# Turning the expert sums of the second feed-forward layer in pairs, with new order tables

## The chip, the cores and the metric

The kernel runs on the 8 cores of one Trainium2 chip. Each core has five engines: TensorE (PE, with its weight loads as PEld), VectorE (DVE), ScalarE (ACT), GpSimd (POOL) and SyncE (SP). The metric is the device time in microseconds of the slowest core. The four sequences of 512 tokens are shared out so that two cores work on one sequence; each stores 256 rows of the result.

## What is computed

The reference, cut to what matters:

```
x = x + 0.5 * L0_ffn(layernorm(x))     # 8 experts of width 176, top 2, gated by silu
x = x + L0_attn(layernorm(x))          # gated linear attention (a scan)
x = x + 0.5 * L0_ffn(layernorm(x))
x = x + 0.5 * L1_ffn(layernorm(x))     # 8 experts of width 512, top 2
x = x + L1_attn(layernorm(x))          # spiking attention, 16 heads
x = x + 0.5 * L1_ffn(layernorm(x))

L1_ffn: probs = softmax(x @ gate_w + gate_b); the top 2, normalised, give comb
        h = silu(x @ w1[e] + b1[e]);  y[e] = h @ w2[e] + b2[e]
        out = sum over e of comb[:, e] * y[e]
```

All experts are computed for all tokens; the gates of those not picked are zero.

## The kernel before

Tokens are worked on in chunks of 256 rows (two tiles of 128, T = 2). Before the spiking attention both chunks of the sequence are done on each core, after it only the core's own one. So the second layer's experts run in three calls: `up1.0`, `up1.1` before the attention and `up1.2` after it (and likewise `down1`, `sum1`). A call has 8 experts and 16 groups g of 256 hidden units, two groups an expert.

One expert group goes through these steps. `up1` makes the hidden values on TensorE (six 256-column matmuls in split precision: high by high, low by high, high by low). `up1` on ScalarE applies silu. VectorE casts the group to its high part (`h_hi`), and the low part (`h_lo`) is made by VectorE for even groups and by GpSimd for most odd ones (LOW_POOL). `down1` on TensorE multiplies by the second matrix into bank Y1. After two groups, `sum1` on ScalarE writes y with bias and a factor of 0.25 into `y_buf` (two buffers). `sum1` on TensorE transposes y into a half of the bank called SPREAD, token tile by token tile. `sum1` on VectorE multiplies by the gates and adds to x, one instruction for each of two tiles. The eighth expert of calls 1 and 2 is done with fp32 matmuls that give rows at once, so it needs no transposes; `last1` adds its bias.

The order of the work of each engine is written out by hand in tables of words such as `down1.2:5-7` (part, call, steps). Each engine walks its table; semaphores tie the engines. `m_y` counts the copied y's, `m_turn` the turned experts, `m_x` the VectorE sums (two an expert). Step `sum1.j:e` of TensorE waits for every earlier sum on VectorE (`need(pe, m_x, T * X)`), because all use the same half of SPREAD, and for y of expert e. ScalarE's y of expert X waits until expert X - 2 is turned; `down1` of expert X on TensorE waits until y of X - 2 is copied.

Some steps on TensorE are fillers: `idle.n:k` and `keep_busy` run matmuls on `idle_rows`, whose result nobody reads. `idle.2:4` has five of them and waits for the last scaled spikes (`scaled 1`). Around the attention the parts are `fire` (spikes: bias, square, scaled, spikes on VectorE), `norm` (statistics, power on GpSimd, normalised rows, transposes), `look` (the attention products on TensorE: 0 bias, 1 early keys and values, 2 and 5 turned queries, 3, 4 late parts, 6 near positions, 7 out, 8 and 9 the output projection). `out.0:0-6` on GpSimd prepares the output projection, which `look.0:0` waits for. `split0` and `split1` cut weights into high and low parts.

Of the kernel before, what the change touches and what calls it, by code (L numbers as in the profile page):

```python
# [32 lines left out]
E = 8  # L33
# [131 lines left out]
def in_order(text):  # L165
# [13 lines left out]
    idle.5:0-3 norm.0:0 idle.5:4-5 route.0:0 up0.0:0-1 idle.5:6-7 up0.0:2-3 route.0:1 norm.1:0 up0.0:4-5 idle.5:8  # L179
    spread0.0:0 route.1:0 up0.0:6-7 down0.0:0-1 up0.0:8 turn.0:0 route.1:1 up0.0:9-10 down0.0:2 up0.1:0 down0.0:3  # L180
    up0.1:1 down0.0:4 up0.1:2 spread0.1:0 down0.0:5 up0.1:3 idle.5:9 up0.1:4 idle.5:10-11 up0.1:5 turn.0:1 down0.1:0
    up0.1:6 norm.2:0 up0.1:7 scan.0:0-1 down0.1:1 scan.0:2 up0.1:8 scan.0:3-4 up0.1:9 scan.0:5-6 up0.1:10 scan.0:7
    down0.1:2-5 scan.0:8-11 idle.0:0 norm.3:0 scan.0:12 idle.6:0 scan.0:13 scan.1:0-1 scan.0:14 scan.1:2-3 scan.0:15
    scan.1:4-5 idle.0:1 scan.0:16 scan.1:6 idle.6:1 idle.0:2 scan.0:17 scan.1:7-8 idle.6:2 idle.0:3 idle.6:3
    scan.1:9-11 norm.4:0 idle.0:4 idle.6:4 scan.1:12-13 up0.2:0 route.2:0 scan.1:14 up0.2:1-2 scan.1:15 up0.2:3
    idle.0:5 up0.2:4 scan.1:16 idle.6:5 up0.2:5 route.2:1 scan.1:17 up0.2:6 idle.0:6 up0.2:7 idle.6:6 up0.2:8 idle.0:7
    idle.6:7 idle.0:8 idle.6:8-9 spread0.2:0 norm.5:0 up0.2:9-10 route.3:0 down0.2:0 up0.3:0-1 down0.2:1 up0.3:2
    down0.2:2 up0.3:3 route.3:1 down0.2:3 up0.3:4-5 down0.2:4 spread0.3:0 down0.2:5 up0.3:6 down0.3:0 up0.3:7-8
# [1462 lines left out]
```

## Time and profile before

| | |
|---|---|
| time, median of 3 runs | 196.03 us (195.79 to 196.05) |
| the profiled execution's own time | 195.42 us |
| its span, slowest core | 193.6 us (cores 193.1 to 193.6) |
| busy: TensorE, its weight loads | 188.0 us (97%), 177.2 us (92%) |
| busy: VectorE, ScalarE, GpSimd | 147.3 us (76%), 95.2 us (49%), 77.8 us (40%) |
| TensorE in the chain that ended last | 94% |
| expert stage of calls 0 and 1 | 97.0 to 149.9 us |
| spike and attention stage | 149.9 to 164.0 us |
| expert stage of call 2 | 164.0 to 189.3 us |

The span runs from the first to the last instruction; the time also holds what lies around it. The granted TensorE clock is 0.998 to 1.000 on all cores. A matmul's end is modelled in the profile, so the distance between the starts of matmuls or weight loads tells more than their lengths.

### The profile page before, as it was taken

The page shows a single profiled execution, that of the slowest core. Times are in us where ns is not written, and L with a number is a line of the kernel's source. Part 1 is how long each engine was busy: PE and PEld are TensorE (multiplying, and loading weights), DVE is VectorE, ACT ScalarE, POOL GpSimd, SP SyncE. Part 2 cuts the span into 40 slices and gives each one's busy share as a digit, 9 for nine tenths or more (in the row PEclk, how much of TensorE's full clock was granted, in tenths as well). Part 3 has the DMA queues.
Part 4 walks back from the last instruction along what each step waited for, and adds up shares of the span by engine and source line. Part 5 has one row for each costly group of instructions (what it writes and reads, how often), then busy time and mean ns, then how long its engine had stood idle before and what let it go on. Part 6 is the DMA issues. An engine that isn't in the chain of part 4 may idle for free.

```text
span 193.6 us, 4360 instructions; the slowest of 8 cores (193.1 to 193.6 us)
## 1 busy us (share of the span) xinstructions
PE 188.0 (97%) x1542; PEld 177.2 (92%) x1542; DVE 147.3 (76%) x460; ACT 95.2 (49%) x265; POOL 77.8 (40%) x94
## 2 busy tenths in 40 slices
PE   7999999999999999999999999999999989999993
PEld 5889998999898999999999999999988777999992
DVE  1388777889698768958879867889878966667853
ACT  3265644640640343552467747657475421667550
POOL 5110594001031066947755854146441511254620
PEclk9999999999999999999999999999999999999999
DMA  5999633000000014442000000000000000000000
GB/s 113 191 317 314 237 108 112 2 0 0 3 2 3 0 36 132 107 110 59 0 0 3 0 0 3 2 2 3 0 0 3 0 0 5 0 0 2 3 0 27
DMA packets 5383, 9.20 MB, mean 48 GB/s; under 512 B 754, under 2 KB 2162, under 8 KB 5362
## 3 DMA queue, kind: packets, MB, share of 16 engines
q1 hardware_dynamic: 5074, 8.83, 16.1%
q8 instruction: 12, 0.20, 0.4%
q10 hardware_dynamic: 288, 0.10, 0.2%
q14 instruction: 9, 0.07, 0.1%
HBM read 8.80 MB, written 0.13 MB: 46 GB/s over the span
## 4 chain that ended last, share of the span: by engine, by line
PE 94%; DVE 2%; issue 1%; POOL 1%; ACT 0%; DVEq 0%; POOLq 0%
PE bank L411 89%; PE bank L1333 3%; PE bank L559 1%; PE bank L626 0%; DVE x_own L1366 0%; POOL rstd L460 0%; ACT gw L1077 0%; DVE x_own L1348 0%; PE bank L751 0%; PE bank L554 0%; PE bank L548 0%; DVE fired L1087 0%; DVE stats L501 0%; PE bank L769 0%; DVE x_own L1107 0%
## 5 line engine op out<-in xcount | busy, mean ns | idle before, releaser
L411 PE MATMUL bank<-xT_hi,w_hi 128*128 128x256 f32 x162 | 49.0, 302 | 0.0
L1265 ACT ACTIVATE hid<-bank,cols 128x256 f32<-128x256 f32 x96 | 38.6, 475 | 18.5 <-PE bank L411 18.3
L411 PE MATMUL bank<-xT_lo,w_hi 128*128 128x256 f32 x162 | 45.6, 281 | 0.0
L411 PE MATMUL bank<-xT_hi,w_lo 128*128 128x256 f32 x162 | 45.5, 281 | 0.0
L1284 POOL TENSOR_TENSOR h_lo<-hid,h_hi 128x512 fp32r<-128x512 f32 x21 | 30.8, 1467 | 35.5 <-DVE h_hi L1274 35.5
L411 PEld LDWEIGHTS bank<-xT_hi,w_hi 128*128 128x128 f32 x162 | 30.6, 189 | 0.2 <-issue 0.2
L411 PEld LDWEIGHTS bank<-xT_hi,w_lo 128*128 128x128 f32 x162 | 30.7, 190 | 0.0
L411 PEld LDWEIGHTS bank<-xT_lo,w_hi 128*128 128x128 f32 x162 | 30.5, 188 | 0.0
L411 PE MATMUL bank<-idle_rows 128*128 128x256 bf16 x209 | 28.6, 289 | 1.2 <-POOL idle_rows L1585 1.1
L1159 ACT ACTIVATE s_buf<-bank 128x256 f32<-128x256 f32 x44 | 16.9, 384 | 25.9 <-PE bank L411 25.6
L1274 DVE CAST h_hi<-hid 128x512 fp32r<-128x512 f32 x44 | 22.9, 528 | 7.7 <-PE bank L411 4.3
L1434 POOL TENSOR_TENSOR w_lo<-raw,w_hi 128x256 fp32r<-128x256 f32 x32 | 22.7, 740 | 14.0 <-ACT w_hi L1426 13.9
L1166 DVE TENSOR_TENSOR hid<-bank,s_buf 128x256 f32<-128x256 f32 x44 | 18.4, 422 | 10.2 <-ACT s_buf L1159 10.0
L411 PE MATMUL bank<-h_hi,w_hi 128*128 128x256 f32 x88 | 25.9, 294 | 0.0
L411 PEld LDWEIGHTS bank<-idle_rows 128*128 128x128 bf16 x209 | 20.9, 104 | 5.2 <-POOL idle_rows L1585 1.1
L411 PE MATMUL bank<-h_lo,w_hi 128*128 128x256 f32 x88 | 24.7, 281 | 0.0
L411 PE MATMUL bank<-h_hi,w_lo 128*128 128x256 f32 x88 | 24.7, 280 | 0.0
L411 PE MATMUL bank<-w_down,hid 128*128 128x128 f32 x176 | 22.7, 275 | 0.0
L411 PEld LDWEIGHTS bank<-w_down,hid 128*128 128x128 f32 x176 | 21.4, 192 | 0.6 <-issue 0.5
L460 POOL TENSOR_TENSOR rstd<-mom,small 128x2 f32<-128x2 f32 x11 | 8.2, 746 | 31.5 <-DVE mom L456 31.5
L411 PEld LDWEIGHTS bank<-h_hi,w_lo 128*128 128x128 f32 x88 | 16.6, 189 | 0.1
L411 PEld LDWEIGHTS bank<-h_hi,w_hi 128*128 128x128 f32 x88 | 16.6, 189 | 0.1
(184 smaller groups left out, 331.7 us busy)
## 6 DMA issues: line engine op xcount, KB each, us to landing
raw<-in_w SPq DMA_DIRECT2D x16, 256.0 KB, 3.0
rows<-in_rows SPq DMA_DIRECT2D x1, 836.5 KB, 10.1
gw<-in_w SPq DMA_DIRECT2D x1, 512.0 KB, 8.1
w_down<-in_w SPq DMA_DIRECT2D x1, 448.0 KB, 9.9
gw<-in_w SPq DMA_DIRECT2D x1, 384.0 KB, 7.6
gw<-in_wt SPq DMA_DIRECT2D x1, 320.0 KB, 9.1
x<-in_x SPq DMA_DIRECT2D x2, 128.0 KB, 3.2
gw<-in_w SPq DMA_DIRECT2D x2, 128.0 KB, 4.5
```

The lines of the kernel that those rows point to most:

```text
L411: return nc.tensor.matmul(dst, lhsT, rhs, start=start, stop=stop)
L460: return nc.gpsimd.tensor_tensor(dst, mo[:, :, 1], neg_half[:, 0:dst.shape[1]], ALU.pow)
L559: last = nc.tensor.transpose(side(c)[:, cut(t)], rows_[t], ident)
L1159: nc.scalar.activation(s_buf[:, n % 2, :], half_of(UP[n % 2], 0), ACT.Silu).then_inc(f_silu, 1)
L1166: nc.vector.tensor_tensor(half_of(hid[:, G % HIDS, :], t % 2), half_of(UP[n % 2], 1), s_buf[:, n % 2, :], ALU.mult).then_inc(f_hp, 1)
L1265: nc.scalar.activation(half_of(hid[:, G % HIDS, :], k), half_of(UP[G % 2], k), ACT.Silu, bias=cols[:, t:t + 1]).then_inc(m_silu, 1)
L1274: nc.vector.tensor_copy(h_hi[:, G % RING, :], hid[:, G % HIDS, :]).then_inc(m_hi, 1)
L1284: engine.tensor_tensor(h_lo[:, G % RING, :], hid[:, G % HIDS, :], h_hi[:, G % RING, :].bitcast(F32), ALU.subtract).then_inc(done, 1)
L1333: last = nc.tensor.transpose(half_of(SPREAD, 0)[:, cut(t)], y_buf[:, X % 2, cut(t)], ident)
L1434: nc.gpsimd.tensor_tensor(flat(w1_lo, low, low + w), raw1[:, k % W1_RING, part * w * P:(part + 1) * w * P], flat(w1_hi, low, low + w).bitc ...
```

## The change

TensorE's step `sum1.j:n` now turns two experts, 2n and 2n + 1, one into each half of the SPREAD bank, one behind the other; n runs over 0 to 3. Where the second is the eighth expert of calls 1 and 2, which needs no turning, only the first is turned. The step waits once for VectorE's sums of all earlier pairs and for both y's. Each expert still adds one to `m_turn`. VectorE still sums expert by expert, but waits for both experts of its pair to be turned (`sums_turned`), and reads the half of its expert's number.

The tables of all four engines are new, for the whole kernel. TensorE's has 300 steps in place of 310, the other three have as many as before, and outside `sum1` each part has the same steps. The diff, cut: of the tables only the lines around the places that the text speaks of.

```diff
 TENSOR_ORDER
-    route.5:0 sum1.0:1 down1.0:8-9 up1.0:13-14 down1.0:10 sum1.0:2 up1.0:15 up1.1:0 down1.0:11 sum1.0:3 up1.1:1
...
-    down1.1:8 up1.1:11-12 sum1.1:2 down1.1:9-10 sum1.1:3 up1.1:13-14 sum1.1:4 down1.1:11 fire.0:0-1 down1.1:12 sum1.1:5
-    down1.1:13 up1.1:15 sum1.1:6 down1.1:14-15 norm.9:0 fire.1:0-1 look.0:0 idle.1:0-1 idle.2:0-4 look.0:1-9 idle.3:0-4
-    idle.4:0-1 norm.10:0 idle.4:2 up1.2:0-1 route.6:0 up1.2:2-3 down1.2:0 up1.2:4-5 down1.2:1-2 up1.2:6-7 down1.2:3
-    up1.2:8 down1.2:4 sum1.2:0 up1.2:9-10 down1.2:5-7 sum1.2:1 up1.2:11-12 down1.2:8 sum1.2:2 up1.2:13 down1.2:9-10
-    sum1.2:3 up1.2:14 down1.2:11 up1.2:15 sum1.2:4 down1.2:12-13 sum1.2:5 down1.2:14 sum1.2:6 down1.2:15""")
+    up1.0:4 down1.0:1 up1.0:5-6 down1.0:2 up1.0:7-8 down1.0:3 up1.0:9-10 norm.7:0 down1.0:4-5 up1.0:11 route.5:0
+    sum1.0:0 up1.0:12 down1.0:6 up1.0:13-14 down1.0:7-8 up1.0:15 down1.0:9 up1.1:0 sum1.0:1 down1.0:10-11 up1.1:1-2
...
+    down1.1:4 up1.1:9-10 down1.1:5 sum1.1:0 up1.1:11-12 down1.1:6-8 up1.1:13-14 norm.8:0 sum1.1:1 down1.1:9-11
+    fire.0:0-1 sum1.1:2 down1.1:12-13 up1.1:15 sum1.1:3 down1.1:14-15 norm.9:0 look.0:0 fire.1:0-1 idle.1:0-1
+    idle.2:0-3 look.0:1-7 idle.2:4 look.0:8-9 idle.3:0-4 idle.4:0-1 norm.10:0 idle.4:2 up1.2:0-1 route.6:0 up1.2:2-3
+    down1.2:0 up1.2:4-5 down1.2:1-2 up1.2:6-7 down1.2:3 up1.2:8 down1.2:4-5 up1.2:9 sum1.2:0 up1.2:10 down1.2:6-7
+    up1.2:11-12 down1.2:8-9 up1.2:13-14 sum1.2:1 down1.2:10-12 up1.2:15 sum1.2:2 down1.2:13-14 sum1.2:3 down1.2:15""")
 SCALAR_ORDER
-    up1.1:13-14 sum1.1:5-6 up1.1:15 fire.0:0-1 norm.9:0 fire.1:0-1 look.0:0-3 norm.10:0 up1.2:0-6 route.6:0 sum1.2:0
-    up1.2:7-8 sum1.2:1 up1.2:9-10 sum1.2:2 up1.2:11-12 sum1.2:3-4 up1.2:13 sum1.2:5 up1.2:14 sum1.2:6 up1.2:15""")
+    sum1.1:1 up1.1:8 route.5:0 up1.1:9-10 sum1.1:2 up1.1:11-12 sum1.1:3 up1.1:13-14 norm.8:0 sum1.1:4-5 fire.0:0-1
+    sum1.1:6 up1.1:15 norm.9:0 fire.1:0-1 look.0:0-3 norm.10:0 up1.2:0-6 sum1.2:0-1 up1.2:7-9 route.6:0 sum1.2:2
+    up1.2:10-12 sum1.2:3 up1.2:13-14 sum1.2:4-5 up1.2:15 sum1.2:6""")
 VECTOR_ORDER
-    down1.2:13 sum1.2:1 down1.2:15-17 last1.2:0 sum1.2:2 down1.2:18-20 sum1.2:3-6 last1.2:1 sum1.2:7""")
+    last1.2:0 down1.2:14-17 sum1.2:0-1 down1.2:18-19 sum1.2:2 down1.2:20 sum1.2:3-6 last1.2:1 sum1.2:7""")
 GPSIMD_ORDER
-    split1.0:8 norm.4:0 scan.1:0 split1.0:9-13 norm.5:0 out.0:0-1 split1.0:14-25 out.0:2-5 norm.6:0 split1.0:26-29
-    out.0:6 norm.7:0 down1.0:0-3 split1.0:30-31 down1.0:4-6 down1.1:0-4 norm.8:0 down1.1:5-6 fire.0:0 norm.9:0 fire.0:1
+    norm.4:0 scan.1:0 split1.0:11-12 norm.5:0 split1.0:13-25 out.0:0 split1.0:26-28 norm.6:0 down1.0:0 norm.7:0
+    down1.0:1-2 split1.0:29-30 out.0:1-3 down1.0:3-5 split1.0:31 down1.0:6 down1.1:0-3 norm.8:0 down1.1:4-6 out.0:4-6
+    fire.0:0-1 norm.9:0 fire.1:0-1 norm.10:0 down1.2:0-6""")
...
+        def sums_turned(X):
+
+            return sums_before(X // 2 * 2 + 2)
+
-        def sum1_tensor(pe, j, e):
-            X = E * j + e
+        def sum1_tensor(pe, j, n):
+
+            X = E * j + 2 * n
             if X == 0:
                 pe.wait_ge(f_h, G0 * CALLS0)
             need(pe, m_x, T * X)
-            pe.wait_ge(m_y, sums_before(X + 1))
-            for t in range(T):
-                last = nc.tensor.transpose(half_of(SPREAD, 0)[:, cut(t)], y_buf[:, X % 2, cut(t)], ident)
-            last.then_inc(m_turn, 1)
+            pe.wait_ge(m_y, sums_turned(X))
+            for e in (X, X + 1):
+                if not in_rows(e):
+                    for t in range(T):
+                        last = nc.tensor.transpose(half_of(SPREAD, e % 2)[:, cut(t)], y_buf[:, e % 2, cut(t)], ident)
+                    last.then_inc(m_turn, 1)
...
-                dve.wait_ge(m_turn, sums_before(X + 1))
+                dve.wait_ge(m_turn, sums_turned(X))
...
-                y, gate = half_of(SPREAD, 0), gate_of[:, c, :, e]
+                y, gate = half_of(SPREAD, X % 2), gate_of[:, c, :, e]
```

## Rows read from the trace of the kernel before

**Rows 1.** The page, busy time of each engine and share of the span:

```profile
PE 188.0 (97%) x1542; PEld 177.2 (92%) x1542; DVE 147.3 (76%) x460; ACT 95.2 (49%) x265; POOL 77.8 (40%) x94
```

**Rows 2.** The page, the chain that ended last, by engine and by line:

```profile
PE 94%; DVE 2%; issue 1%; POOL 1%; ACT 0%; DVEq 0%; POOLq 0%
PE bank L411 89%; PE bank L1333 3%; PE bank L559 1%; PE bank L626 0%; DVE x_own L1366 0%; POOL rstd L460 0%; ACT gw L1077 0%; DVE x_own L1348 0%; PE bank L751 0%; PE bank L554 0%; PE bank L548 0%; DVE fired L1087 0%; DVE stats L501 0%; PE bank L769 0%; DVE x_own L1107 0%
```

**Rows 3.** The chain in order of time (start us, us, what), expert stages:

```profile
117.62 0.22 PE bank L1333 x2
117.84 2.11 PE bank L411 x18
...
175.77 3.52 PE bank L411 x30
```

**Rows 4.** Waits of the weight loads (us, times, longest), the three longest named ones:

```profile
PEld bank L411 <- POOL idle_rows L1585: 1.1, 1, 1.1
PEld bank L411 <- DVE fired L1087: 0.8, 1, 0.8
PEld bank L548 <- DVE x L1366: 0.6, 1, 0.6
```

**Rows 5.** Timeline of the spike stage (start us, us, instruction), TensorE and VectorE:

```profile
149.89 0.59 PE L548 MATMUL bank<-consts,x 128*128 128x128 f32 x2 [0.45 <-DVE x L1366]
150.58 1.56 PE L411 MATMUL bank<-wt_spikes,xn 128*128 128x384 f32 x4
152.63 3.98 PE L411 MATMUL bank<-idle_rows 128*128 128x256 bf16 x35
154.98 1.78 DVE L975 SCALAR_TENSOR_TENSOR spk<-rows,arstd,gw 128x128 bf16<-128x128 f32 x6
157.01 0.27 PE L411 MATMUL bank<-ident_own,spk 128*128 128x128 bf16 x2
```

**Rows 6.** Windows, spike stage (length; PE, PEld, DVE, ACT, POOL busy; clock, DMA, GB/s):

```profile
150.10:156.80 6.70, 6.59 (x54) 5.28 (x54) 6.44 (x23) 2.11 (x12) 3.66 (x4) 1.00 0.00 0
```

**Rows 7.** Timeline of the last 6 us, TensorE, its weight loads and VectorE:

```profile
187.80 0.38 PE L1333 MATMUL bank<-consts,y_buf 128*128 128x128 f32 x2
188.02 1.06 PE L411 MATMUL bank<-raw,hid 128*128 128x128 f32 x8
188.22 0.61 DVE L1366 SCALAR_TENSOR_TENSOR x_own<-bank,gate_of,x_own 128x128 f32<-128x128 f32 x2 [1.02 <-PE bank L1333]
188.91 0.41 PE L1333 MATMUL bank<-consts,y_buf 128*128 128x128 f32 x2
189.26 0.97 PEld L411 LDWEIGHTS bank<-raw,hid 128*128 128x128 f32 x8 [0.17 <-ACT hid L1265]
189.36 0.61 DVE L1366 SCALAR_TENSOR_TENSOR x_own<-bank,gate_of,x_own 128x128 f32<-128x128 f32 x2 [0.53 <-PE bank L1333]
190.01 0.61 DVE L1348 SCALAR_TENSOR_TENSOR x_own<-rows,last_gate,x_own 128x128 f32<-128x128 f32 x2
190.72 0.61 DVE L1366 SCALAR_TENSOR_TENSOR x_own<-bank,last_gate,x_own 128x128 f32<-128x128 f32 x2
```

**Rows 8.** Casts beside GpSimd: timeline, the casts' group by tile and by line:

```profile
179.20 1.67 POOL L1284 TENSOR_TENSOR h_lo<-hid,h_hi 128x512 fp32r<-128x512 f32 x1 [1.33 <-DVE h_hi L1274]
180.16 0.99 DVE L1274 CAST h_hi<-hid 128x512 fp32r<-128x512 f32 x1
...
L1274 DVE CAST h_hi<-hid x44: 406/427/1152, 98.7 to 184.5; 128x512 fp32r<-128x512 f32 x44
...
L1274 DVE CAST h_hi<-hid 128x512 fp32r<-128x512 f32 x30 | 15.8, 535 | 2.8 <-ACT hid L1265 1.3 <-PE bank L411 1.2
...
89.37 1.16 POOL L1397 TENSOR_TENSOR out_whole<-out_whole,out_w 128x512 f32<-128x512 f32 x1
```

**Rows 9.** By tile: expert transposes and fillers (ns min/median/max, first and last start):

```profile
L1333 PE MATMUL bank<-consts,y_buf x44: 270/272/327, 105.5 to 189.1; 128*128 128x128 f32 x44
...
L411 PE MATMUL bank<-idle_rows x209: 272/273/421, 1.1 to 164.4; 128*128 128x256 bf16 x105
```

More of the change, by code:

```diff
@@ L178 @@
 TENSOR_ORDER = in_order("""
[L179 to L188, printed above, removed]
@@ new lines @@
+    idle.5:0-3 norm.0:0 idle.5:4-5 up0.0:0-1 route.0:0 up0.0:2-3 idle.5:6 norm.1:0 up0.0:4-5 route.0:1 up0.0:6-7
+    idle.5:7 spread0.0:0 up0.0:8-9 route.1:0 up0.0:10 down0.0:0 turn.0:0 down0.0:1-2 route.1:1 idle.5:8 up0.1:0-1
+    down0.0:3-5 up0.1:2-3 idle.5:9 spread0.1:0 idle.5:10-11 up0.1:4-5 turn.0:1 norm.2:0 up0.1:6-7 scan.0:0-1 down0.1:0
+    up0.1:8-9 scan.0:2-3 down0.1:1 scan.0:4-5 up0.1:10 down0.1:2 scan.0:6-7 down0.1:3-5 scan.0:8-11 idle.0:0 norm.3:0
+    idle.6:0 scan.0:12-13 scan.1:0-1 scan.0:14 scan.1:2-3 idle.0:1 scan.0:15 scan.1:4-5 scan.0:16 idle.6:1 scan.1:6
@@ new lines @@
+VECTOR_ORDER = in_order("""
+    norm.0:0-2 norm.1:0-2 up0.0:0-1 route.0:0-6 up0.0:2-3 wgate.0:0 route.0:7-8 up0.0:4-5 norm.1:3 route.0:9 wgate.0:1
+    up0.0:6-7 split0.0:0 up0.0:8 down0.0:0-3 up0.0:9-10 route.1:0-8 split0.0:1 down0.0:4-5 turn.0:0 up0.1:0 split0.0:2
+    up0.1:1 route.1:9 end0.0:0 norm.2:0-1 up0.1:2-3 down0.1:0 norm.2:2 up0.1:4-5 turn.0:1-2 down0.1:1 up0.1:6-7
+    down0.1:2-3 scan.0:0-2 up0.1:8-9 scan.0:3-5 score.0:0 up0.1:10 down0.1:4-5 scan.0:6-9 score.0:1-2 end0.1:0
+    norm.3:0-1 scan.0:10 score.0:3 scan.0:11-12 norm.3:2 scan.0:13-14 score.0:4 scan.0:15-16 scan.1:0-3 scan.0:17
+    score.1:0 scan.1:4 scan.0:18-19 score.1:1 scan.1:5-7 score.1:2 scan.1:8-9 scan.0:20 scan.1:10 norm.4:0-1
+    scan.1:11-12 norm.4:2-3 scan.1:13 score.1:3 scan.1:14 score.1:4 up0.2:0-1 route.2:0-2 scan.1:15-16 route.2:3-6
+    up0.2:2 rows.0:0 up0.2:3 scan.1:17-18 up0.2:4 scan.1:19 rows.0:1 route.2:7-8 up0.2:5 scan.1:20 up0.2:6 norm.5:0-1
+    up0.2:7-8 norm.5:2 route.2:9 norm.5:3 up0.2:9 down0.2:0-4 route.3:0-3 up0.2:10 route.3:4 down0.2:5 route.3:5-8
+    up0.3:0-2 route.3:9 up0.3:3-5 down0.3:0-2 up0.3:6-7 end0.2:0 norm.6:0-1 down0.3:3 up0.3:8-9 down0.3:4 norm.6:2
+    up0.3:10 down0.3:5 norm.6:3 down1.0:0-2 end0.3:0 norm.7:0-1 down1.0:3 down1.0:5 down1.0:4 down1.0:6 norm.7:2
+    route.4:0 down1.0:8 route.4:1-4 down1.0:7 route.4:5-7 down1.0:9 norm.7:3 down1.0:11 down1.0:10 down1.0:12-13
+    route.4:8 route.5:0 sum1.0:0 down1.0:14 sum1.0:1 down1.0:15 down1.0:17 down1.0:16 sum1.0:2 route.5:1 down1.0:18
+    down1.0:20 down1.0:19 sum1.0:3 route.5:2-3 down1.0:21-24 down1.1:0-2 route.5:4-5 sum1.0:4-5 rows.0:2 down1.1:3-6
+    sum1.0:6 down1.1:7-8 route.5:6 down1.1:9 route.5:7-8 sum1.0:7 down1.1:10-12 norm.8:0-1 last1.1:0 down1.1:13
+    rows.0:3 down1.1:14 sum1.1:0-1 down1.1:15 down1.1:17 down1.1:16 sum1.1:2 own.0:0 down1.1:18-20 sum1.1:3 fire.0:0-1
+    sum1.1:4-5 fire.0:2-3 sum1.1:6 last1.1:1 fire.0:4 sum1.1:7 norm.9:0-1 fire.0:5 fire.1:0-1 fire.0:6 fire.1:2-6
+    look.0:0-1 own.0:1 look.0:2-5 norm.10:0-3 down1.2:0-5 route.6:0-3 down1.2:6-12 route.6:4-5 down1.2:13 route.6:6-8
+    last1.2:0 down1.2:14-17 sum1.2:0-1 down1.2:18-19 sum1.2:2 down1.2:20 sum1.2:3-6 last1.2:1 sum1.2:7""")
```

48 lines of the change are left out of this document (14 added, 34 removed).

## The prediction

> **What bounds the kernel now.** I read the page's busy shares first: TensorE is busy 97% of the span, VectorE 76%, ScalarE 49%, GpSimd 40%, and the profiled span is 193.6 us [rows 1]. Then the chain that ended last: 94% of it is TensorE, nearly all through the one matmul helper, and the transposes of this change are 3% [rows 2]. The chain in order of time shows how densely TensorE runs in the expert stage. Two transposes take 0.22 us, 18 matmuls take 2.11 us (0.117 each), 30 take 3.52 (0.117 each), and nothing stands between the groups [rows 3]. So a stop for a sum costs its two transposes and no more: there is no bubble for changing from the products to the transposes and back.
>
> The waits of the weight loads are the stalls that TensorE really has: 1.1 us at the start, 0.8 for the fired spikes and 0.6 at the end of the second expert call [rows 4]; the others of that view are smaller still. The timeline then tells what could move: the spike stage after the second call [rows 5, 6], the last 6 us [rows 7], and the casts of VectorE beside GpSimd [rows 8].
>
> The time is therefore the sum of TensorE's fixed work, its stalls, and a tail of VectorE's sums and the store. An order table can only change the stalls.
>
> **What the change does to TensorE's work.** The steps of the old and the new table are the same for every part but the sums: 8, 7 and 7 single sums become 4, 4 and 4 pairs. The expert transposes stay 44 (22 sums, two each), and the filler matmuls 209 [rows 9]. Ten stops fewer at no bubble each is 0. Every expert's increment for the readers also stays. I take 0 for the pairing by itself on TensorE; bounds are 0 and -0.22 us, as if ten stops had cost 0.02 each, twice the rounding of those rows.
>
> **What pairing delays.** The second transpose pair now sits in the other half of the same bank, VectorE starts on neither half before both are written, and TensorE comes back to the bank only after VectorE has used both. The hold is worked out at the tightest place, the end. In before, two transposes start at 187.80 and VectorE starts 0.42 later; two more transposes make it 0.64. Two sums take 0.65 (189.36 to 190.01, a group and its dependent successor), the other two 0.61, the wait 0.05: the bank is free 1.95 us after the pair's start [rows 7]. TensorE has in that time four transposes (0.44), one split down step of six matmuls (0.71) and one fp32 down step of eight (0.89, 188.02 to 188.91) [rows 7]: 2.04 us. The margin is 0.09 us, so I cost it at 0. Before, VectorE's last read ended at 188.83 and the transposes came at 188.91, the same thin margin, so the tail behind it does not get shorter either. ScalarE now makes the last hidden group before the last y instead of after it. That takes away a 0.17 us wait of the last matmuls [rows 7], but VectorE's three groups of sums, 189.36 to 191.33, run on without them. Value 0, bounds 0 and -0.17.
>
> At the other pairs I walked the new order by hand with durations of the trace: 0.7 us for an up or down step (six at 0.117), 0.65 for a sum, 0.43 for a cast, 1.3 to 1.7 for a low part on GpSimd [rows 3, 7, 8]. The closest is the second pair of the last call. After down step 8 TensorE has one down and two up steps, 2.1 us. VectorE has the cast of group 11 (0.43), two sums (1.26) and some 0.25 of waits, 1.95. It arrives in time with 0.15 us to spare.
>
> **What the new tables move.** In the spike stage the fifth filler step of five matmuls (idle.2:4) goes from ahead of the attention products to behind the product that makes the outputs (look.0:7). Before, 35 fillers run from 152.63 to about 156.4 and only then the products start, while the last spikes are done at 156.76 (154.98 + 1.78). The last query turn starts at 157.01; with TensorE free it can start about 0.05 after 156.76, at 156.82 [rows 5]. So the output product comes 0.2 us earlier, and the moved filler (five at (156.4 - 152.63) / 35 = 0.108, 0.54 us) lies in the 0.8 us hole before the fired product [rows 4]. Value -0.2, bounds 0 and -0.54. The six bias matmuls (look.0:0) go into the gap between the transposes of 149.89 and the products of 150.58 [rows 5]; but VectorE is busy for 6.44 of the 6.70 us that follow [rows 6], so nothing there is waiting for TensorE: 0.
>
> At the end of the second call ScalarE squares the spikes before it copies the last y; by the same walk the squares end 0.2 us after y's down step, in time within 0.1. GpSimd's out steps 1 to 6, of which the longest take 1.16 us [rows 8], leave the first layer for the expert stage. There they lie beside VectorE's casts. One cast in before shows what this does: started at 180.16 beside a GpSimd low part that ran 179.20 to 180.87, it ended at 181.15, 0.28 after the other, and took 0.99 us instead of 0.43 [rows 8]. Each new overlap costs VectorE 0 to 1.2 us (the longest out step), and TensorE only what exceeds a margin of 0.1 to 0.6. By the walk of the first call the three out steps there end at about 111.8, their low part at 113.1, and TensorE wants it at 113.7 to 114.4. Value +0.1 us, between 0 and +0.9.
>
> The Trainium skill's page "SBUF — State Buffer", section "Who interferes with whom", says that the pair of ports which VectorE and GpSimd share is an exclusive lock, and the later one fully blocks. The trace agrees: the 0.99 us cast ended after the low part. It speaks against moving GpSimd work beside the casts, and its price is that of the rows above.
>
> The start of the tables is changed too. Walked in the same way, what TensorE waits for there comes 0 to 0.2 us before TensorE does. I take 0, between 0 and +0.5; this is the least sure part.
>
> Sum: 193.6 - 0.2 + 0.1 = 193.5 us of span. The profiled run took 195.42 us, 1.8 around its span, and the median of the runs shown, 196.03, is 0.6 above it. So -0.1 on the median: **195.9 us**. A difference under 0.2% (0.39 us) can't be told from no change.
>
> **The rivals.** *A, no change* (0.46): the sum above, 195.65 to 196.4.
>
> *B, faster* (0.27): TensorE is the bound in the spike stage too, as the chain has it. Then the bias matmuls in the gap (149.89 to 150.58 less two transposes) give 0.45 us and the moved filler its whole 0.54, the last wait 0.17: up to -1.1, middle -0.7, 195.3 us. For it: TensorE is busy for 6.59 of the 6.70 us [rows 6]. Against it: VectorE is as busy there, and the fillers wait for VectorE's steps anyway. Above 0.4 us it decides.
>
> *C, slower* (0.27): the hold of the pair. VectorE owes two sums at once (1.26 us in place of 0.61) and its casts queue behind them; where one cast also meets a GpSimd step (+0.56), the 0.1 to 0.2 us margin is gone and TensorE stands about 0.4. There are nine pair stops besides the last of each call, and two such of the nine decide it by themselves even against the 0.2 gained; I price it at +0.4 to +1.2, middle +0.8, 196.8 us. For it: 0.54 us mean of a cast beside 0.43 alone in this stage, so overlaps are common [rows 8]. Against it: VectorE still sat idle for 1.0 us before the sum of 188.22 [rows 7].
>
> **Numbers.** Range 195.2 to 196.9, which leaves about 0.1 of B below and 0.1 of C above; A's own is 195.65 to 196.4. Faster by over 0.2%: 0.28, within: 0.46, slower: 0.26, from the three cases, a little of A on either side.
>
> **What would show it.** 44 transposes, in groups of four at 0.43 to 0.44 us in the chain, with no new wait of the weight loads on VectorE's sums (A) or with several of 0.1 to 0.5 (C). The fired wait down from 0.8 to about 0.3, the query turn of the second tile within 0.1 us of the last spike, and the stretch from the last sum of the second call to the fired product 0.2 shorter (A) or 0.6 and more (B). The casts' mean well above 0.54 us would speak for C. The prediction is wrong if the weight loads' waits in the expert stage grow by more than 0.4 us together, or if the start loses time against before.

## The result and the profile after

The changed kernel takes 197.77 us (median of 17 executions, 195.89 to 199.88) where the kernel before took 196.05 us (17 executions, 195.73 to 197.74): a ratio of 1.0067, 95% interval 1.0046 to 1.0088. That is slower, if by less than 1%, and the median is 1.9 us above the 195.9 us forecast. The profiled execution took 198.57 us, 1.8 more than its span of 196.8. In some executions, before's too, the cores of a die or two fell far behind (over 215 us); they are left out of all comparisons, and the ratio here leaves out the four above 198.9 us as well. The ratios are close to those of the averages (here 197.51 to 196.20 us) and not to those of the medians.

The first view to read is the list of cores (span and mean granted clock), since in before it was 0.998 to 1.000 everywhere:

```profile
core 0: 196.0 us, clock 0.986
core 1: 196.8 us, clock 0.975
core 2: 193.2 us, clock 0.999
core 3: 195.8 us, clock 0.988
core 4: 195.2 us, clock 0.990
core 5: 194.9 us, clock 0.990
core 6: 194.2 us, clock 0.995
core 7: 195.1 us, clock 0.993
```

The only core at full clock, core 2, has a span of 193.2 us, inside before's 193.1 to 193.6 and 0.3 from the forecast sum of 193.5. The others are 1 to 3.6 us longer. The windows of core 1 show where (us, then busy time and count of PE, PEld, DVE, ACT, POOL; granted clock, DMA share, GB/s):

```profile
14.00:16.00 2.00, 2.00 (x12) 1.60 (x11) 1.52 (x5) 1.00 (x3) 0.00 (x0) 1.00 1.07 334
16.00:22.00 6.00, 6.00 (x36) 5.48 (x35) 4.97 (x16) 2.57 (x6) 1.97 (x2) 0.84 0.95 322
22.00:31.00 9.00, 9.00 (x70) 8.92 (x68) 6.02 (x21) 5.00 (x12) 3.88 (x2) 0.81 0.10 33
...
60.00:62.00 2.00, 2.00 (x22) 1.66 (x20) 1.97 (x10) 0.00 (x0) 0.08 (x1) 1.00 0.00 0
62.00:64.00 2.00, 2.00 (x15) 1.59 (x15) 1.20 (x4) 0.00 (x0) 0.72 (x1) 0.71 0.03 8
64.00:66.00 2.00, 2.00 (x12) 1.36 (x11) 0.80 (x3) 0.38 (x1) 0.00 (x0) 0.50 0.00 0
66.00:68.00 2.00, 2.00 (x19) 1.94 (x17) 1.35 (x4) 0.46 (x2) 0.00 (x0) 0.94 0.00 0
```

There are two kinds of fall. In the front, in layer 0's first calls, the granted clock is 0.81 from about 17 us to 32 us, between the levels of 1.2 and 2.4 GHz (core 0 too; cores 4 to 7 only until about 22 us); in the scan it is 0.50, the lower level, for some 4 us, and TensorE issues 12 matmuls in 2 us where it issued 22 from 60 to 62. In the 2 us before either fall TensorE was busy throughout.

In 9 of these 17 executions some core has a mean clock under 0.988, which no execution in the comparisons below has. Their median is 198.76 us, that of the other eight 197.43. So the falls of the front, seen in the profile, most likely came in about half of this set of executions; the clock by stretches is on record for the profiled one alone.

The busy shares [rows 1] and the chain [rows 2] say nothing of this:

```profile
PE 191.4 (97%) x1542; PEld 179.6 (91%) x1542; DVE 151.4 (77%) x460; ACT 96.0 (49%) x265; POOL 79.2 (40%) x94
PE 92%; DVE 4%; issue 1%; POOL 1%; ACT 0%; DVEq 0%; POOLq 0%
```

TensorE's 3.4 us more of busy time are the same 1542 matmuls, some at a lower clock. The waits of the weight loads (us, times, longest) have no new entry for VectorE's sums (at the pairs' transposes stands one wait of 0.2 us without a named cause), and the wait for the fired spikes fell from 0.8 [rows 4] to 0.3. New is a wait of 0.7 us for the spikes, to which TensorE now comes before they are ready:

```profile
PEld bank L407 <- POOL idle_rows L1588: 1.1, 1, 1.1
PEld bank L407 <- issue: 0.9, 4, 0.3
PEld bank L407 <- DVE spk L971: 0.7, 2, 0.5
PEld bank L544 <- DVE x L1369: 0.6, 1, 0.6
...
PEld bank L407 <- DVE fired L1083: 0.3, 1, 0.3
```

For the steps of the prediction core 2 is the one to read. Its spike stage, which answers to [rows 5]:

```profile
149.59 0.59 PE L544 MATMUL bank<-consts,x 128*128 128x128 f32 x2 [0.45 <-DVE x L1369]
150.02 0.82 PE L407 MATMUL bank<-out_w,minus_half 128*128 128x256 bf16 x6
...
151.96 3.44 PE L407 MATMUL bank<-idle_rows 128*128 128x256 bf16 x30
...
154.68 1.77 DVE L971 SCALAR_TENSOR_TENSOR spk<-rows,arstd,gw 128x128 bf16<-128x128 f32 x6
...
156.51 0.28 PE L407 MATMUL bank<-ident_own,spk 128*128 128x128 bf16 x2
...
158.13 0.84 PE L407 MATMUL bank<-out_w,fired 128*128 128x128 bf16 x12
```

The last spike is done at 156.45 (154.68 + 1.77) and the query turn starts 0.06 behind it. From the transposes of 149.59 to the output projection are 8.54 us; in before they were 8.73 (149.89 to 158.62):

```profile
158.62 0.84 PE L411 MATMUL bank<-out_w,fired 128*128 128x128 bf16 x12 [0.58 <-DVE fired L1087]
```

And its last sums, which answer to [rows 7]:

```profile
186.46 0.60 PE L1336 MATMUL bank<-consts,y_buf 128*128 128x128 f32 x4
187.10 1.32 DVE L1369 SCALAR_TENSOR_TENSOR x_own<-bank,gate_of,x_own 128x128 f32<-128x128 f32 x4 [1.56 <-PE bank L1336]
188.51 0.41 PE L1336 MATMUL bank<-consts,y_buf 128*128 128x128 f32 x2
188.95 0.61 DVE L1369 SCALAR_TENSOR_TENSOR x_own<-bank,gate_of,x_own 128x128 f32<-128x128 f32 x2 [0.53 <-PE bank L1336]
```

Four transposes, VectorE 0.64 us behind their start, four sums until 188.42, and TensorE back in the bank at 188.51 without a wait: the 0.64 and the margin of 0.09 are those of the forecast.

### The profile page after: what moved, and what is told of

It is laid out like the page before. It is cut to its first block, busy times and chain, and to the rows that moved or that the text cites. A ratio compares the mean times of both kernels' runs of the same rounds, so it can differ in the third digit from the quotient of the medians.

```text
span 196.8 us, 4350 instructions; the slowest of 8 cores (193.2 to 196.8 us)
## 1 busy us (share of the span) xinstructions
PE 191.4 (97%) x1542; PEld 179.6 (91%) x1542; DVE 151.4 (77%) x460; ACT 96.0 (49%) x265; POOL 79.2 (40%) x94
## 4 chain that ended last, share of the span: by engine, by line
PE 92%; DVE 4%; issue 1%; POOL 1%; ACT 0%; DVEq 0%; POOLq 0%
PE bank L407 87%; PE bank L1336 3%; PE bank L555 1%; DVE spk L971 1%; POOL rstd L456 1%; DVE stats L497 0%; PE bank L622 0%; DVE x_own L1369 0%; DVE gw L963 0%; ACT gw L1073 0%; DVE x_own L1351 0%; DVE x L1369 0%; PE bank L747 0%; PE bank L550 0%; DVE mom L450 0%
## 5 line engine op out<-in xcount | busy, mean ns | idle before, releaser
L407 PE MATMUL bank<-xT_hi,w_hi 128*128 128x256 f32 x162 | 47.9, 296 | 0.0
L1280 POOL TENSOR_TENSOR h_lo<-hid,h_hi 128x512 fp32r<-128x512 f32 x21 | 29.9, 1422 | 37.2 <-DVE h_hi L1270 37.1
L1437 POOL TENSOR_TENSOR w_lo<-raw,w_hi 128x256 fp32r<-128x256 f32 x32 | 23.4, 759 | 25.6 <-ACT w_hi L1429 25.5
L407 PE MATMUL bank<-idle_rows 128*128 128x256 bf16 x209 | 30.4, 294 | 1.1 <-POOL idle_rows L1588 1.1
L1155 ACT ACTIVATE s_buf<-bank 128x256 f32<-128x256 f32 x44 | 16.7, 382 | 30.3 <-PE bank L407 30.3
L1270 DVE CAST h_hi<-hid 128x512 fp32r<-128x512 f32 x44 | 21.5, 496 | 6.9 <-ACT hid L1261 4.4
L407 PEld LDWEIGHTS bank<-idle_rows 128*128 128x128 bf16 x209 | 21.2, 106 | 5.7 <-POOL idle_rows L1588 1.1
L407 PE MATMUL bank<-h_hi,w_hi 128*128 128x256 f32 x88 | 25.3, 287 | 0.0
L407 PEld LDWEIGHTS bank<-w_down,hid 128*128 128x128 f32 x176 | 22.1, 199 | 0.2
L456 POOL TENSOR_TENSOR rstd<-mom,small 128x2 f32<-128x2 f32 x11 | 8.7, 794 | 28.2 <-DVE mom L452 28.0
L1280 DVE TENSOR_TENSOR h_lo<-hid,h_hi 128x512 fp32r<-128x512 f32 x23 | 18.4, 802 | 0.4
```

What stands on the lines that cost most here:

```text
L407: return nc.tensor.matmul(dst, lhsT, rhs, start=start, stop=stop)
L456: return nc.gpsimd.tensor_tensor(dst, mo[:, :, 1], neg_half[:, 0:dst.shape[1]], ALU.pow)
L1155: nc.scalar.activation(s_buf[:, n % 2, :], half_of(UP[n % 2], 0), ACT.Silu).then_inc(f_silu, 1)
L1270: nc.vector.tensor_copy(h_hi[:, G % RING, :], hid[:, G % HIDS, :]).then_inc(m_hi, 1)
L1280: engine.tensor_tensor(h_lo[:, G % RING, :], hid[:, G % HIDS, :], h_hi[:, G % RING, :].bitcast(F32), ALU.subtract).then_inc(done, 1)
L1437: nc.gpsimd.tensor_tensor(flat(w1_lo, low, low + w), raw1[:, k % W1_RING, part * w * P:(part + 1) * w * P], flat(w1_hi, low, low + w).bitc ...
```

## The experiments

One measure is used throughout. The transposes of normalised rows (norm.0, norm.3, norm.5, norm.10) have the same steps of TensorE ahead of them in every table, so their starts cut an execution into four stretches. The one exception is norm.5: the new order has one up step (0.8 us) ahead of it and six fillers and a gate product (0.8 us together) behind it where the old has them the other way round, which leaves the lengths as they were within 0.1 us. A core is called at full clock here when its mean granted clock over the span is at least 0.996, and one with a fall has less than 0.992.

### Splicing old and new tables

The first four kernels have the changed code and differ in the tables only. In the first all tables are before's, with each pair where its second sum stood (`sum1.0:0` and `sum1.1:0` some steps earlier). The last call, with before's line above:

```diff
-    up1.2:8 down1.2:4 sum1.2:0 up1.2:9-10 down1.2:5-7 sum1.2:1 up1.2:11-12 down1.2:8 sum1.2:2 up1.2:13 down1.2:9-10
-    sum1.2:3 up1.2:14 down1.2:11 up1.2:15 sum1.2:4 down1.2:12-13 sum1.2:5 down1.2:14 sum1.2:6 down1.2:15
+    up1.2:8 down1.2:4 up1.2:9-10
+    down1.2:5-7 sum1.2:0 up1.2:11-12 down1.2:8 up1.2:13 down1.2:9-10 sum1.2:1 up1.2:14 down1.2:11 up1.2:15
+    down1.2:12-13 sum1.2:2 down1.2:14 sum1.2:3 down1.2:15
```

> Pairs of experts, but the order tables of before (each pair where the old table turned the second of its experts, two pairs a little earlier). Theory clock: the loss lies in the granted TensorE clock, which fell in the first-layer and scan part of the new tables, and pairing has no part in it. Then every core keeps a mean clock of 0.998 or more and the time is 196.0 to 196.6, the rest of it from pairs that were never fitted to these tables. Theory pair hold: TensorE waits at the pairs; then the weight loads show 0.5 to 1.5 us of waits on VectorE's sums in the expert stage and the time is 196.8 or more at full clock.

Measured: 204.42 us against 196.11, ratio 1.0445 (1.0422 to 1.0468), in the profiled execution all cores within 201.1 to 202.5 us of span at a clock of 0.995 or more. Both expectations missed: the time is some 8 us above the first and far beyond the 0.5 to 1.5 us of the second. The chain in order of time on core 0 shows what a pair costs in tables that don't fit it:

```profile
125.44 0.45 PE bank L1342 x4
...
125.91 0.04 DVE x L1375
...
126.18 0.34 DVE x L1375
126.52 0.61 DVE h_lo L1286
...
127.17 3.28 PE bank L413 x24
...
138.22 0.23 PE bank L1342 x2
...
138.53 0.04 ACT y_buf L1325
...
138.91 0.84 ACT hid L1267 x2
...
139.79 1.69 PE bank L413 x12
```

Two mechanisms. At 125.44 VectorE waited for the pair's turns, then summed, and the low part that stands behind the sums in its table came late: the weight loads stood 1.54 us. At 138.22 it is ScalarE: the copy of the next y waits until its `y_buf` is turned, which a pair does later, and the hidden groups behind the copy are late; the weight loads stood 0.62 us. Over the run ScalarE waits 14.3 us for the transposes before its y copies; in before that wait is 8.1 us, and for the products. New waits of TensorE's weight loads on this core are 2.6 us for low parts (1.5 of VectorE, 1.1 of GpSimd), 2.0 for hidden groups and y (1.2 and 0.8), 1.7 for VectorE's sums at the pairs (1.0 and 0.7), and 1.2 more without a named cause. The sums and VectorE's low part are rival C's mechanism, at several times its price; the copies of ScalarE stand in no rival.

The second kernel has before's tables up to the experts (`up1.0:0` on TensorE and ScalarE, `down1.0:0` on the other two) and the new order of the rest; the third is the other way round; the fourth is the changed kernel itself on this chip.

> Pairs; the first layer and the scan in the order of before, the new tables from the first step of the second layer's first expert call on. Theory clock, in its form that the first part of the new tables is to blame: full clock on all cores, and the 0.2 us of the spike stage show, so 195.7 to 196.0. Theory pair hold, or theory casts (GpSimd's out steps beside VectorE's casts): the loss of the changed kernel stays in whole, 197 or more.

> The reverse: the first layer and the scan in the new order, then the order of before with pairs. Theory clock: the granted clock falls on several cores between 16 and 31 us and on single cores near 62 us, mean clocks of 0.975 to 0.995, and the time is 197 to 199 as for the changed kernel. Theories pair hold and casts: near 196.1 at full clock.

> The changed kernel itself again, on the chip of the three others. Theory clock: 197 to 198.5 as median, its spread over 3 us wide, with core clocks of 0.975 to 0.995 in most executions and about 195.9 where all cores stay at full clock. Every other theory: the same time in each execution, at full clock.

| kernel (one chip; before 196.11) | us | ratio (95%) |
|---|---|---|
| old tables, then new | 195.78 | 0.9990 (0.9975 to 1.0004) |
| new tables, then old | 207.27 | 1.0572 (1.0545 to 1.0598) |
| changed kernel again | 197.02 | 1.0053 (1.0034 to 1.0072) |

The second came as the clock theory had it. The third missed its 197 to 199 us by 8: behind the new front the old order of the experts costs what it cost in the first kernel and some more (norm.5 to norm.10 94.2 to 95.4 us, the end 32.4 to 32.9; in the first kernel 92.9 to 93.2 and 32.5 to 32.7, in before 87.0 to 87.2 and 30.0 to 30.3), so it says nothing of the clock. With the new order of the experts, the pairs cost nothing that shows; the loss lies in the tables ahead of them. And it is not the clock alone, so the expectation for the fourth failed too: in its profile the changed kernel's cores are here at 0.997 to 1.000, five of its six executions have all cores at full clock, and their median is 197.02 us where before's at full clock is 195.93, 1.1 less. Its front on core 1 shows why:

```profile
18.39 0.38 ACT L1155 ACTIVATE s_buf<-bank 128x256 f32<-128x256 f32 x1 [0.48 <-PE bank L407]
20.21 0.63 ACT L1429 ACTIVATE w_hi<-raw 128x512 fp32r<-128x512 f32 x1 [1.43 <-DMA raw<-in_w]
...
21.27 0.36 ACT L1155 ACTIVATE s_buf<-bank 128x256 f32<-128x256 f32 x1
...
23.67 0.19 DVE L679 TENSOR_TENSOR gates<-picks 128x32 f32<-128x32 f32 x1
23.91 0.14 PEld L622 LDWEIGHTS bank<-consts,gates 128*64 128x64 f32 x2 [0.64 <-DVE gates L679]
```

The new table has ScalarE's first cast of a w1 piece (`split1.0:0`) ahead of the last hidden group of layer 0's first call. The piece has not landed: ScalarE stands 1.43 us, the silu behind it, then VectorE's gates, then TensorE, 0.64 us, and later two waits of 0.35 us for hidden groups. On the eight cores ScalarE's waits for pieces total 0.7 to 3.3 us; in before, one core's is 0.5. A second place of this kind is in layer 0's fourth call, at 79 to 86 us: on cores 4 and 7 two or three casts wait for their pieces there (up to 1.49 us each), and norm.5 to norm.10 takes 87.5 and 87.6 us where the other six cores take 87.0 to 87.1.

### Which part of the tables, and the spike stage alone

Four kernels on a second chip. One moves that cast (and GpSimd's low part of it) later in the changed kernel:

```diff
 SCALAR_ORDER
-    up0.0:6-9 split1.0:0 split0.0:2 up0.0:10 turn.0:0 route.1:0 split0.0:3-4 route.1:1
+    up0.0:6-9 split0.0:2 up0.0:10 turn.0:0 route.1:0 split0.0:3-4 split1.0:0 route.1:1
 GPSIMD_ORDER
-    split1.0:0 split0.0:0-1
+    split0.0:0-1 split1.0:0
```

> The new kernel, but ScalarE's first cast of a piece of w1 (split1.0:0) stands behind split0.0:4 instead of behind up0.0:9, and GpSimd's low part of that piece behind split0.0:1. Theory 'a late piece': in the new kernel at full clock this cast waits 0.7 to 1.4 us for its transfer, and the second tile's gates, the layer-0 hidden groups and TensorE stand behind it; with the cast later the waits of the weight loads for the gates (0.3 to 0.6 us) and for the hidden groups (about 0.35 each, two) go, and the time falls by 0.5 to 1.2 us against the new kernel's, to 195.8 to 196.5. Rival 'the front is slower for other reasons' (its two waits for the second normalised rows, the clock): within 0.3 us of the new kernel's 197.0.

> The tables of before up to the third statistics (norm.3) on all engines, the new order of the rest, with pairs. Stretches between the transposes of normalised rows: the front (norm.0 to norm.3) takes 41.8 us in before and 42.3 to 43.6 in the new kernel; the rest, from norm.3 to the end, takes 145.0 us in before and 144.4 to 144.9 in the new one. Theory 'the loss is in the front alone': span 193.0, time 195.4 to 195.8, at least as fast as before. Rival 'the loss is spread over the tables (layer 0's third and fourth call too)': 196.2 to 196.8.

> The new tables up to norm.3, before's order of layer 0's third and fourth call, and the new order of the expert calls with pairs. Theory 'the loss is in the front alone': as the new kernel, 196.7 to 197.4, with the casts of the first piece of w1 waiting 0.7 to 1.4 us for their transfer on most cores. Rival 'spread': 196.0 to 196.4.

The last one is the kernel before, single sums and all, with two moves on TensorE:

```diff
-    norm.9:0 fire.1:0-1 look.0:0 idle.1:0-1 idle.2:0-4 look.0:1-9
+    norm.9:0 look.0:0 fire.1:0-1 idle.1:0-1 idle.2:0-3 look.0:1-7 idle.2:4 look.0:8-9
```

> The kernel before with single sums and its own tables, but for two moves in TensorE's: look.0:0 ahead of fire.1:0-1, and the filler step idle.2:4 behind look.0:7. The prediction's step: -0.2 us, the wait for the fired spikes down from 0.8 to about 0.3, the query turn 0.05 us behind the last spike; time 195.7 to 196.0 beside before's on the same chip. Rival B (TensorE is the bound there): -0.7 us, 195.4 or less. If it is -0.2 to -0.5, nothing is left of the gain for the pairs themselves, as the expert and spike stages together took 0.4 to 0.5 us less in the kernel with the old tables up to the experts.

| kernel | us | ratio (95%) | median span, cores at full clock | cores with a fall |
|---|---|---|---|---|
| cast later | 196.16 | 1.0023 (0.9994 to 1.0053) | 193.6 | 1 of 48 |
| old front, new rest | 197.18 | 1.0055 (1.0036 to 1.0074) | 193.1 | 13 of 48 |
| new front, old middle, new experts | 196.60 (4 executions) | 1.0036 (1.0013 to 1.0059) | 194.0 | 2 of 32 |
| before, spike moves only | 195.91 | 1.0000 (0.9980 to 1.0019) | 193.3 | 4 of 48 |
| before (same chip) | 196.05 | | 193.5 | 4 of 80 |

The cast is a cause. Moving that one step on two engines takes the changed kernel from 0.9 us above before on the first chip to 0.1 above it here, inside the expected 195.8 to 196.5, and the front is 42.3 to 42.4 us long on all eight cores. That the chip is another doesn't explain it: on this same chip "new front", whose cast stands where the changed kernel has it, has fronts of 42.2 to 43.3 us. Over the 24 cores of the profiles of "new front" and of the changed kernel on the first and the third chip, the front follows the cast: it is 42.2 to 42.3 us long where the cast starts at most 12.9 us after the core's first transposes, 42.8 to 43.2 where that is 13.0 to 13.3 us, and 43.2 to 43.5 at 13.4 to 13.8.

The spike moves give 0.2 us of span, as costed, and the stretch that holds them agrees (norm.5 to norm.10 87.0 us against 87.2), but the ratio of the times, 1.0000, doesn't tell them from nothing. "New front", at 196.60, lies between its two expectations. The old front has the expected spans, 193.1 us at full clock and the shortest of all, and yet misses the expected 195.4 to 195.8 by 1.4 us, because every one of its six executions had a core with a fall, and these cores' spans are 195.1.

### The margin, the second tile's rows, and the clock again

Four kernels on a third chip: the cast later and `norm.2:0` a step later; old then new tables again; the same with the second pair of the last call a step earlier; and the changed kernel again.

```diff
-    up0.1:4-5 turn.0:1 norm.2:0 up0.1:6-7          (two moves)
+    up0.1:4-5 turn.0:1 up0.1:6 norm.2:0 up0.1:7
...
-    up1.2:13-14 sum1.2:1 down1.2:10-12             (pair earlier)
+    up1.2:13 sum1.2:1 up1.2:14 down1.2:10-12
```

> The new kernel with the cast of w1's first piece later (as in the run with that move alone) and with norm.2:0, the transposes of the second tile's normalised rows in the front, one TensorE step later, behind up0.1:6. Theory 'the front lost by two steps that TensorE or ScalarE came to too early': the waits of 0.24 us (VectorE's xn) and 0.29 us (issue) at these transposes go, the front (norm.0 to norm.3) takes 41.8 us again at full clock, the cores at full clock have a span of 193.0 to 193.2 and the time is 195.4 to 195.8 where no core's clock falls. Rival 'the waits of these transposes are covered elsewhere': 193.6 and 196.1, as with the one move.

> The same kernel as the first with before's tables up to the experts and the new order of the rest, once more, beside before on another chip. Theory: cores at full clock 193.2 us of span against before's 193.5 to 193.6, time 0.2 to 0.3 us under before's. Rival: no difference that can be told.

> The kernel with before's tables up to the experts and the new order of the rest, with one move: the second pair of the last call (sum1.2:1) stands one up step earlier, ahead of up1.2:14. The prediction gave this pair a margin of 0.15 us; in the trace VectorE's two sums end 0.2 us before its transposes. Theory 'the hold of the pair is as walked': TensorE waits there for VectorE's x_own some 0.5 us, and the time grows by 0.3 to 0.6 us. Rival 'wider margins than walked': below 0.2 us.

> The new kernel a third time, for the granted clock. In its first profile the clock was 0.81 from 16 to 23 or 31 us on six cores, and in the second on another chip it was full on all. Theory 'the falls to 0.81 belong to the chip or its state and the 0.8 us that remain at full clock to the tables': cores at full clock 194.4 us of span again, time 197.0 us or, with falls, up to 198. Rival 'the tables alone call for the falls': again five cores or more at 0.81 in the front.

| kernel (12 executions each, before 33) | us | ratio (95%) | all cores at full clock | a core with a fall |
|---|---|---|---|---|
| two moves | 196.16 | 1.0018 (0.9991 to 1.0044) | 196.09 (9) | 197.64 (3) |
| old then new | 195.78 | 0.9978 (0.9964 to 0.9991) | 195.64 (8) | 196.17 (4) |
| pair earlier | 196.61 | 1.0030 (1.0016 to 1.0045) | 196.47 (5) | 196.82 (7) |
| changed kernel | 197.43 | 1.0053 (1.0031 to 1.0074) | 196.31 (5) | 197.66 (7) |
| before | 196.10 | | 195.98 (18) | 196.33 (15) |

The last two columns are medians, with the number of executions. "Old then new" is the version to keep: 0.3 us faster than before, by an interval that here leaves out no change, though on the first chip it didn't quite (0.9975 to 1.0004), and 1.6 us faster than the changed kernel.

*Two moves* missed: the waits at the transposes went, but TensorE then waited 0.7 us for layer 0's hidden groups, the front stayed at 42.3 to 42.4 us, and the rival was right. The last 0.5 us of the front is not explained; in the changed kernel it shows as the two waits at these transposes (0.24 and 0.29 us), and they only moved.

*Pair earlier* came out as walked in kind. Moved ahead by 0.7 us, the pair waits for VectorE's two sums:

```profile
181.42 1.31 DVE L1374 SCALAR_TENSOR_TENSOR x_own<-bank,gate_of,x_own 128x128 f32<-128x128 f32 x4
182.79 0.42 PEld L1341 LDWEIGHTS bank<-consts,y_buf 128*128 128x128 f32 x4 [0.63 <-DVE x_own L1374]
```

0.63 of 0.70 us waited leaves a margin of about 0.1 us where 0.15 was forecast. The time grew by 0.83 us, more than the expected 0.3 to 0.6 and some 0.2 more than this wait.

*The changed kernel again* has two groups of executions, 196.2 to 196.5 us and 197.3 to 197.9 us, and what divides them is whether a core fell. In its two further profiles, on two chips, no core had 0.81 in the front, so the tables alone don't call for those falls. The expected full-clock span of 194.4 us did not come back either: it is 193.9 here, with 196.31 us.

The front of that kernel on core 2, where the piece is nearly in time:

```profile
18.45 0.38 ACT L1155 ACTIVATE s_buf<-bank 128x256 f32<-128x256 f32 x1 [0.48 <-PE bank L407]
19.27 0.63 ACT L1429 ACTIVATE w_hi<-raw 128x512 fp32r<-128x512 f32 x1 [0.43 <-DMA raw<-in_w]
```

The cast starts 0.9 us earlier than on core 1 of the second run, and TensorE's wait for the gates is gone. Stretches in us, each on a core at full clock:

| | before, core 0 | spike moves only, core 7 | old then new, core 0 | changed (third), core 2 | changed (second), core 3 |
|---|---|---|---|---|---|
| norm.0 to norm.3 (front) | 41.8 | 41.8 | 41.8 | 42.3 | 43.5 |
| norm.3 to norm.5 (scan) | 27.7 | 27.7 | 27.7 | 27.4 | 27.4 |
| norm.5 to norm.10 | 87.2 | 87.0 | 86.8 | 87.1 | 87.0 |
| norm.10 to the end | 30.1 | 30.0 | 30.2 | 30.0 | 29.8 |
| sum | 186.8 | 186.5 | 186.5 | 186.8 | 187.8 |

So at full clock, and with the piece there, the changed kernel is on this core as long as before; with the piece late it is 1.0 us longer.

On the cores with a fall the same measure gives the price of one: the scan takes 29.0 us in place of 27.4 in the new order (six cores, falls at 60 to 66 us) and 29.3 in place of 27.7 in before's order (five cores, falls at 48 to 54 us), 1.6 us in both.

### The fillers of the scan

What was left was whether the new order of the fillers places the fall in the scan. The move, on the kernel with the old front:

```diff
-    scan.1:8-11 idle.0:3 idle.6:3 norm.4:0
+    scan.1:8 idle.0:3 idle.6:3 scan.1:9-11 norm.4:0
```

> The kernel with before's tables up to norm.3 and the new order of the rest, with one move in TensorE's table: the filler steps idle.0:3 and idle.6:3 (eight matmuls) stand ahead of scan.1:9-11 again, as in before, and not behind them. Without the move TensorE runs 32 short scan matmuls one behind the other (57.6 to 61.0 us), and on the core where the clock fell it fell right behind them, to 0.50 for some 4 us; 13 of 48 cores' spans showed a mean clock under 0.992 and every execution had one. Theory 'this stretch without fillers calls for the fall': at most 2 in 10 executions have such a core, and the time is that of full clock, 195.2 to 195.6. Rival 'the fall has nothing to do with these fillers': some core falls in most executions again, 196.7 to 197.4.

> The kernel with before's tables up to norm.3 and the new order of the rest, once more and unchanged, as the control of the run with the moved fillers, on the same chip. Both theories: as the first time, cores at full clock 193.1 us of span, a core with a fall in most executions, its span 195 to 195.3, time 196.7 to 197.4.

> The new kernel with the cast of w1's first piece later and the same filler move in the scan. Theory: no core, or hardly one, has a mean clock under 0.992, spans at full clock 193.6, time 195.9 to 196.2 with no execution above 197. Rival: some executions at 197.6 to 197.9 as with the cast alone.

| kernel (before 196.05) | us | ratio (95%) | cores with a fall |
|---|---|---|---|
| old front, fillers moved | 198.36 | 1.0116 (1.0094 to 1.0137) | 34 of 48 |
| old front, control | 197.07 | 1.0042 (1.0019 to 1.0066) | 19 of 72 |
| cast later, fillers moved | 199.66 (3 executions under 215) | 1.0156 (1.0114 to 1.0198) | 20 of 24 |

The theory was wrong in its sign. The filler step waits for VectorE's x, and where it now stands TensorE waits 1.2 us for it; behind that wait the clock falls on six cores of eight. The 1.3 us lost against the control are this wait and not more falls, since nearly every execution of both has one: the scan takes 28.9 us in place of 27.4 on the two cores without a fall, and 30.3 to 30.4 in place of 29.0 on the others. The wait and the windows of core 5 with the fillers moved:

```profile
58.70 0.77 PEld L411 LDWEIGHTS bank<-idle_rows 128*128 128x128 bf16 x8 [1.16 <-DVE x L884]
...
56.00:58.00 2.00, 1.74 (x16) 1.46 (x15) 1.97 (x7) 0.00 (x0) 0.44 (x1) 1.00 0.01 4
58.00:60.00 2.00, 1.30 (x12) 1.22 (x12) 1.97 (x10) 0.00 (x0) 0.12 (x1) 1.00 0.00 0
...
64.00:66.00 2.00, 2.00 (x11) 1.94 (x10) 1.52 (x5) 0.09 (x1) 0.00 (x0) 0.50 0.00 0
```

and of core 4 of the control, which never stood and fell all the same:

```profile
58.00:60.00 2.00, 2.00 (x21) 1.73 (x20) 1.97 (x10) 0.00 (x0) 0.00 (x0) 1.00 0.00 0
60.00:62.00 2.00, 2.00 (x17) 1.61 (x17) 1.51 (x5) 0.00 (x0) 0.80 (x1) 0.81 0.03 8
62.00:64.00 2.00, 2.00 (x12) 1.36 (x11) 0.60 (x2) 0.38 (x1) 0.00 (x0) 0.50 0.00 0
```

Shown is that the order of TensorE's steps in the scan changes how often a core falls: one move, and the wait it brings, took it from 19 of 72 core spans to 34 of 48. What makes one core of the control fall and its neighbour not is open, and so is why the same scan behind the new front has a fall on 8 of 96 cores only.

## Why the prediction was wrong, point by point

- **TensorE's work and its bound.** Right: 1542 matmuls, 97% busy. What I took from it, that an order table can only change the stalls, was wrong: it also moves the granted clock, and the same matmuls then take 191.4 us and not 188.0. The prediction had no term for it, although it rested on a clock of 1.00.
- **The pairing by itself, 0.** Right in the new expert order, as far as it can be told from that order: "old then new", which has the pairs, their order and the spike moves, and "spike moves only" have full-clock spans of 193.2 and 193.3 us, on different chips.
- **The hold of the pair, 0 by thin margins.** Right: 0.09 forecast and 0.09 read at the end; 0.15 forecast and about 0.1 by the moved pair at the second.
- **The spike stage, -0.2.** Right: the stretch is 0.19 us shorter, the query turn 0.06 behind the last spike, the wait 0.3. Alone it is worth 0.2 us of span (193.3 against 193.5), which the times can't tell from nothing.
- **GpSimd's out steps beside the casts, +0.1.** Not contradicted, not isolated: from norm.5 to norm.10 the changed kernel takes 87.0 to 87.1 us on most cores and the two kernels that leave them in layer 0 take 86.8 to 87.0. The walk of the first call was close: on core 2 the three out steps end at 111.9 us and the low part behind them at 113.6 (forecast 111.8 and 113.1), and TensorE does not wait. The casts' longest grew from 1.15 us [rows 8] to 1.54 on core 2, their median stayed at 0.42 and their mean at 0.52 (0.53 in before). That one meets GpSimd longer is what the Trainium skill says of the shared port ("SBUF — State Buffer", "Who interferes with whom"); it decided nothing here.
- **"The start of the tables is changed too ... I take 0, between 0 and +0.5".** This is the step that failed, and the sign that the prediction named for it came: the start loses time against before. I walked what TensorE waits for with durations of before, and took the pieces of w1 as landed. The front costs +0.5 us on every core, and up to +1.7 (43.5 against 41.8) where the first piece is late behind ScalarE's cast, with 0.3 us given back in the scan; on single cores a later piece costs some 0.5 us more in layer 0's fourth call. Its price in executions with all cores at full clock is +0.3 us on one chip (196.31 against 195.98) and +1.1 on another (197.02 against 195.93).
- **The clock, which was no step at all.** It is the larger part of the 1.9 us. Of the changed kernel's 17 executions 14 had a core with a fall, median 198.06 us; the two with all cores at full clock took 195.89 and 196.30, on and near the forecast. The 0.81 of the front cost 2.1 to 2.2 us on the two cores where it lasted 15 us (fronts of 44.4 and 44.5 us against 42.3). A fall in the scan shows in the time as 1.35 us in the new tables (197.66 against 196.31) and as 0.35 in before's order (196.33 against 195.98), although it lengthens the scan by 1.6 us in both. What differs is the core: the five traced falls of before's order are on cores that reach their first transposes 6.1 to 6.7 us into the span, while the latest of the same execution need 7.3 to 7.5 and hide part of the loss; five of the six in the new order are on cores that need 7.0 to 7.5. Why, is open.
- **The rivals.** A holds at full clock in two sets of executions (195.89 and 196.30; median 196.31), and not on the first chip of the experiments, where the first w1 piece is late on seven cores of eight (197.02). B is out: the spike moves alone gave 0.2 us. C got the sign, with a price of at most 1.2 us for a measured 1.7, but not by its mechanism: no pair stop of the changed kernel waits for VectorE's sums. In tables not made for the pairs C's mechanism is real, and a part of the 8 us lost there.

## What to carry to other kernels

When one step of an order written by hand is made larger, the orders around it must be refitted, and a rewrite of the whole table should be split in experiments by stage: here the fitted expert and spike part was worth 0.3 us and the rest of the rewrite lost more. Walk a reordered table by the landing times of its transfers too, core by core, and put a cast behind the latest landing and not the typical one. With eight cores and the slowest one counting, a clock fall that each core suffers in 1 of 12 executions is in half of them: look at every core's granted clock before any wait is read.

## What the runs showed of the hardware

- The granted clock of single cores falls to 0.50 (1.2 GHz) for some 4 us and comes back by itself, as far as the traced cores show; a mean clock under 0.992 stood in 17 of 264 core spans of before on one chip, although TensorE is 97% busy over the span. In the traces it lengthened the scan by 1.6 us on each of 11 cores, in both orders of the scan.
- In the order with the old front and the new scan 19 of 72 core spans had such a mean clock; with a single wait of 1.2 us of TensorE added in the scan, 34 of 48.
- In one profile six cores stood at 0.81 for some 5 to 15 us in the front; in two more of the same kernel none did. The Trainium skill's page "TensorE: Matmul & The Clock Gate", section "Seeing it yourself", tells of a third state, 13/16 of the clock (0.81), which a current limit gives a whole die when three of its cores run dense matmuls. The size agrees with the rows. That it takes the whole die agrees for cores 4 to 7, and not for the other die, where cores 0 and 1 stood at 0.81 while cores 2 and 3 stood at 1.00 from 16 to 31 us.
- The same transfer, a w1 piece of 256 KB, let the waiting ScalarE start between 12.5 and 13.8 us after the core's first transposes, by core and chip (19.0 to 21.2 us into the span).
